# Products of rows with weights over 96 columns instead of 128 in a graph network kernel

## The chip, the cores and the metric

The kernel runs on one core of one Trainium2 chip. The metric is the time of one execution on the device in microseconds (us); less is better. The time before the change is the median of 3 runs.

## What is computed

The input is a graph of N = 100,000 nodes with 96 features each (`x`) and 25,000 directed edges (`src`, `dst`, sorted by `dst`), with 4 features for each edge. Four graph layers follow one another, each with a residual and a layer norm:

```python
x = layernorm(x + L0(x))   # three graph convolutions, ReLU between them
x = layernorm(x + L1(x))   # graph attention with one head, then tanh
x = layernorm(x + L2(x))   # MLPs of nodes, edges and messages, each with batch norm
x = layernorm(x + L3(x))   # mean over neighbours, one hop and two hops, half and half
```

A convolution is `segment_sum((x @ W)[src] * norm, dst) + b`, with a self loop at each node. All weights are 96x96 (the message MLP's are three such blocks), all data are fp32.

## The kernel before

**Two kinds of work.** A node without edges into it only passes through a chain of products with weights: the dense path, over all 100,000 nodes, with the features of a node in 96 partitions and the nodes along the columns. The edges are worked on apart. They are padded to 25,088, and lie in 196 tiles of 128. Four tiles (TG = 4) are a group, so there are 49 groups, in 7 iterations (NI) of 7 (NJ). The result of the edge path is scattered over the dense result at the end.

**Engines.** Each engine has its own program, and semaphores tie them together. All five meet at a barrier after each stage. The stages, in order of time, with their first microsecond in the profile: preparation (0), emlp with tab_put (79), dense1 with tab_get and copy beside it (330), source (1208), conv1 (1770), conv2 (2085), conv3 (2598), att (3153), soft (3654), gat (3708), mlp (4157), norm1 (4317), msg (4331), norm2 (4848), join (4858), source3 (5203), hop1 (5356), final alone (5940), hop2 (6180).

**The dense chain** (`chain_pe_step` and its fellows for the other engines) takes a turn of 2000 nodes, as 4 chunks (c) of 4 blocks of 125 nodes. In source the chunks are 4 times 128 source rows of edges. A turn is 11 steps, run with chunks 0 and 1 half a turn ahead of chunks 2 and 3. On TensorE: step 0 and 1 are products with W1 and W2, weights stationary, 500 columns; step 2, for each block, is a product with `cent` and one with `W3C`, added up in PSUM, where the block's data are the stationary operand (125 columns loaded) and the weights stream through; step 4 and 8 transpose; step 5 is a product with `W["G"]` in the form of step 2; step 9 is one of 500 columns again. There are 23 turns in dense1, 13 in source, and 27 that lie beside the groups of conv2, conv3 and att, the last of them alone.

**The end turns** (`end_pe_turn`) take 4 products of 500 columns with `WN`, then, for each of the 16 blocks, one with `cent` and one with `AN`, data stationary. There are 13 turns in source3 and 50 in final. Of these, 28 lie beside the groups of hop1 and 22 alone.

**The groups** of a convolution: `seg` multiplies the gathered rows (stationary, 96 columns loaded) with a 0/1 matrix of 128 columns; DVE adds the carry (`add_carry`); `rows_` multiplies the result (128 columns loaded) with the weights. msg and join have three such products for each tile, added up in PSUM.

**The padding.** The tiles of weights (`W`, `WM`, `WM3`, `W3C`, `AN`, `AM`, `cent`) are 128 columns wide. The weights fill the first 96 (D), the rest holds zeros. A tile's product fills 128 of the 512 columns of a PSUM bank, and the readers take 96 of them:

```python
def rows_bank(j):
    return ps[:, OB + j % 2].rearrange("p (t f) -> p t f", t=TG)[:, :, 0:D]
```

In the trace each fp32 product is two weight loads (LDWEIGHTS, row PEld) and two matmuls (PE).

Of the kernel before, what the change touches and what calls it, by code (L numbers as in the profile page):

```python
# [13 lines left out]
P = 128  # L14
N, D = 100000, 96
# [4 lines left out]
GW = TG * P  # L20
# [26 lines left out]
def build(nc, a):  # L47
# [5 lines left out]
    with ExitStack() as ctx:  # L53
# [29 lines left out]
        ps = ctx.enter_context(nc.psum_tensor("ps", [P, 8, 512], F32))  # L83
        ZB, OB, DB = 0, 2, 4
# [3 lines left out]
        cent = sb("cent", [D, P])  # L88
        W = {k: sb(f"W{k}", [D + 1, P]) for k in "123GI"}
        WN = sb("WN", [D + 1, D])  # L90
        WE = sb("WE", [DE + 2, D + 2])
        WM = sb("WM", [D, 3, P])
        WM3 = sb("WM3", [D + 2, P])
# [370 lines left out]
        def conv_pe(p):  # L464
            pe = nc.tensor
            pe.sem_inc(S("seg"), NJ)
            rhs = p["W"]

            def seg(i, j):
                g, b = i * NJ + j, j % 2  # L470
                pe.wait_ge(S("S"), at(p, "S", g + 1))
                if p.get("m"):
                    pe.wait_ge(S(f"m{j}"), at(p, f"m{j}", (i + 1) * 16))
                else:
                    pe.wait_ge(S(f"g{j}"), at(p, f"g{j}", (i + 1) * (16 * TG)))
                if p["own"]:
                    pe.wait_ge(S(f"s{j}"), at(p, f"s{j}", (i + 1) * 16))
                    pe.wait_ge(S("D"), at(p, "D", g + 1))
                pe.wait_ge(S("z"), at(p, "z", before(i, j) * TG))
                for t in range(TG):  # L480
                    o = ps[0:D, ZB + b, t * P:(t + 1) * P]
                    ins = pe.matmul(o, ringG[:, j, t], Sm[:, b, t], start=True, stop=not p["own"])  # L482
                    if p["own"]:
                        ins = pe.matmul(o, ringS[:, j, t], Dg[:, b, t], start=False, stop=True)  # L484
                ins.then_inc(S("seg"), 1)


            bank_read = {"relu": "out", "plain": "out", "tanh": "th"}.get(p["tail"], "y")

            def rows_(i, j):  # L490
                g, b = i * NJ + j, j % 2
                pe.wait_ge(S("z"), at(p, "z", (g + 1) * TG))
                pe.wait_ge(S(bank_read), at(p, bank_read, before(i, j)))
                for t in range(TG):
                    ins = pe.matmul(ps[:, OB + b, t * P:(t + 1) * P], zT[:, b, t * P:(t + 1) * P], rhs[:],  # L495
                                    start=True, stop=True)
                ins.then_inc(S("cv"), 1)

            with pe.Fori(0, NI) as i:
                def group(j):  # L500
                    if j + 1 < NJ:
                        seg(i, j + 1)
                    rows_(i, j)
                seg(i, 0)
                spread(p["beside"], i, p["dense_pe"], group)
# [348 lines left out]
        def msg_pe(p):  # L854
            pe = nc.tensor
            pe.sem_inc(S("seg"), NJ)

            def turned(i, j):
                g = i * NJ + j
                pe.wait_ge(S(f"g{j}"), at(p, f"g{j}", (i + 1) * (16 * TG * 2)))  # L860
                pe.wait_ge(S(f"m{j}"), at(p, f"m{j}", (i + 1) * 16))
                pe.wait_ge(S("y"), at(p, "y", g))
                pe.wait_ge(S("th"), at(p, "th", g))
                for t in range(TG):
                    pe.transpose(ps[0:D, DB, t * P:(t + 1) * P], ringG[:, j, t], ident[:])
                for t in range(TG):
                    pe.transpose(ps[0:D, DB + 1, t * P:(t + 1) * P], ringS[:, j, t], ident[:])
                pe.matmul(ps[0:D + 2, DB + 2, 0:GW], WE[:], aux[:, j], start=True, stop=True).then_inc(S("D"), 1)

            def message(i, j):  # L870
                g = i * NJ + j
                pe.wait_ge(S("y"), at(p, "y", g + 1))
                pe.wait_ge(S("th"), at(p, "th", g + 1))
                pe.wait_ge(S("u"), at(p, "u", before(i, j)))
                for t in range(TG):
                    o = ps[:, OB + j % 2, t * P:(t + 1) * P]
                    e = slice(t * P, (t + 1) * P)
                    pe.matmul(o, xsT[:, e], WM[:, 0], start=True, stop=False)
                    pe.matmul(o, xdT[:, e], WM[:, 1], start=False, stop=False)
                    ins = pe.matmul(o, heT[:, e], WM3[:], start=False, stop=True)  # L880
                ins.then_inc(S("cv"), 1)

            def seg(i, j):
                g, b = i * NJ + j, j % 2
                pe.wait_ge(S("S"), at(p, "S", g + 1))
                pe.wait_ge(S("u"), at(p, "u", g + 1))
                pe.wait_ge(S("z"), at(p, "z", before(i, j) * TG))
                for t in range(TG):
                    ins = pe.matmul(ps[0:D, ZB + b, t * P:(t + 1) * P], ringO[:, j, t], Sm[:, b, t],
                                    start=True, stop=True)  # L890
                ins.then_inc(S("seg"), 1)

            with pe.Fori(0, NI) as i:
                turned(i, 0)
                for j in range(NJ):
                    message(i, j)
                    if j + 1 < NJ:
                        turned(i, j + 1)
                    seg(i, j)
# [62 lines left out]
        def join_buf(b):  # L962
            return (wc, wq)[b][0:D, 0:3 * GW].rearrange("p (k e) -> p k e", k=3)
# [29 lines left out]
        def join_pe(p):  # L993
            pe = nc.tensor
            with pe.Fori(0, NI) as i:
                for j in range(NJ):
                    g = i * NJ + j
                    for r in "mrs":
                        pe.wait_ge(S(f"{r}{j}"), at(p, f"{r}{j}", (i + 1) * 16))
                    pe.wait_ge(S("y"), at(p, "y", before(i, j)))  # L1000
                    for t in range(TG):
                        o = ps[:, OB + j % 2, t * P:(t + 1) * P]
                        e = slice(t * P, (t + 1) * P)
                        pe.matmul(o, join_buf(j % 2)[:, 0, e], cent[:], start=True, stop=False)
                        pe.matmul(o, join_buf(j % 2)[:, 1, e], AN[0:D], start=False, stop=False)
                        ins = pe.matmul(o, (wc, wq)[j % 2][0:D + 2, 2 * GW + t * P:2 * GW + (t + 1) * P], AM[:],
                                        start=False, stop=True)
                    ins.then_inc(S("cv"), 1)

# [150 lines left out]
        def part(buf, p, c, q, rows_=D):  # L1160

            return buf[0:rows_, c * p["turn"] // CH + q * p["sub"]:c * p["turn"] // CH + (q + 1) * p["sub"]]
# [109 lines left out]
        def chain_pe_step(p, i, step, cs):  # L1272
            pe = nc.tensor
            n = p["sub"]
            for c in cs:
# [21 lines left out]
                    pe.matmul(bank(p, c), W["2"][0:D, 0:D], cols(wh, p, c), start=True, stop=True).then_inc(R("p2"), 1)  # L1297
                if step == 2:
                    for q in range(CR):
                        o = ps[0:n, DB + c, q * P:(q + 1) * P]  # L1300
                        pe.matmul(o, part(wx, p, c, q), cent[:], start=True, stop=False)  # L1301
                        ins = pe.matmul(o, part(wh, p, c, q, D + 1), W3C[:], start=False, stop=True)  # L1302
                    ins.then_inc(R("p3"), 1)
                if step == 4:
                    pe.wait_ge(R("x1"), dat(p, "x1", g))
# [3 lines left out]
                if step == 5:  # L1309
                    pe.wait_ge(R("e1"), dat(p, "e1", g))  # L1310
                    for q in range(CR):
                        ins = pe.matmul(ps[0:n, DB + c, q * P:(q + 1) * P], part(w1, p, c, q, D + 1), W["G"][:],  # L1312
                                        start=True, stop=True)
                    ins.then_inc(R("pg"), 1)
                if step == 8:
# [207 lines left out]
        def end_pe_turn(p, i, between):  # L1523
            pe = nc.tensor
            for c in range(CH):
                pe.wait_ge(R(f"ld{c}"), dat(p, f"ld{c}", (i + 1) * 16))
                pe.wait_ge(R("y"), dat(p, "y", i * CH + c + 1 - CH))
                pe.matmul(bank(p, c), WN[0:D], cols(w2, p, c), start=True, stop=True).then_inc(R("pn"), 1)  # L1528
            between(0)
            for c in range(CH):  # L1530
                pe.wait_ge(R("rn"), dat(p, "rn", i * CH + c + 1))
                for q in range(CR):
                    o = ps[0:p["sub"], DB + c, q * P:(q + 1) * P]
                    pe.matmul(o, part(w2, p, c, q), cent[:], start=True, stop=False)  # L1534
                    ins = pe.matmul(o, part(wh, p, c, q, D + 1), AN[:], start=False, stop=True)  # L1535
                ins.then_inc(R("p3"), 1)
            between(1)

# [672 lines left out]
```

## Time and profile before

| | |
|---|---|
| median of 3 runs | 6757.35 us (6742.31 to 6758.72) |
| profiled execution, its own time | 6729.37 us |
| its span, first to last instruction | 6727.4 us |
| mean granted TensorE clock | 0.812 |
| products in it (matmul records) | 24,634 |
| DMA | 592.18 MB, 88 GB/s |

The profile is of one execution. Its times are in us from its first instruction, unless marked ns. Engines: PE is TensorE's matmuls, PEld its weight loads, DVE VectorE, ACT ScalarE, POOL GpSimd, SP SyncE. L1535 is line 1535 of the kernel. In `ps<-AN,wh 97*125 97x128` the stationary operand has 97 partitions and 125 columns, the streamed one 97 partitions and 128 columns. The granted clock is 1.00 at 2.4 GHz and 0.50 at 1.2 GHz, and in between where a stretch has both. Matmuls are pipelined, so the duration of one is longer than the distance to the next.

### The profile page before, as it was taken

What the parts mean: (1) busy time and instruction counts of PE and PEld (TensorE: products, weight loads), DVE (VectorE), ACT (ScalarE), POOL (GpSimd) and SP (SyncE); (2) the same over time, 40 slices, a digit from 0 to 9 for tenths busy, and PEclk for the clock granted to TensorE, in tenths of its full rate; (3) what the DMA queues carried; (4) which work ended last, traced back from release to release, by engine and by line L of the source; (5) the groups of instructions that cost most, each with busy time, mean ns of one, the idle gap of its engine ahead of it and who ended that gap; (6) DMA issues with size and microseconds to landing.
All of it is one profiled execution on the core that took longest, in us unless ns stands there. A gap on an engine that the chain in (4) does not pass through costs nothing. (4 is left out here: it accounts for less than half of the span.)

```text
span 6727.4 us, 99356 instructions
## 1 busy us (share of the span) xinstructions
PE 4490.5 (67%) x24634; PEld 3458.2 (51%) x24634; DVE 3549.3 (53%) x12439; ACT 2409.4 (36%) x5319; POOL 2302.9 (34%) x2356
## 2 busy tenths in 40 slices
PE   4157777777766776776776445577765987897332
PEld 1035555555565665555554444366555666676332
DVE  1035555455555556777875665244433455444654
ACT  3135565444433444444454444322100433343000
POOL 2757777000003343333630000177500033301777
PEclk9999999888788888888788667777766988898555
DMA  1011444233343233333431223522243433345432
GB/s 41 2 42 42 118 120 120 92 113 113 101 107 84 79 79 86 86 88 95 123 95 30 73 67 79 137 60 59 59 116 107 128 113 109 109 125 125 75 69 55
DMA packets 772425, 592.18 MB, mean 88 GB/s; under 512 B 585867, under 2 KB 711226, under 8 KB 772112
## 3 DMA queue, kind: packets, MB, share of 16 engines
q1 hardware_dynamic: 696976, 495.39, 26.0%
q0 software_dynamic: 75264, 95.01, 7.4%
q14 instruction: 153, 1.25, 0.1%
q8 instruction: 32, 0.52, 0.0%
HBM read 326.23 MB, written 265.75 MB: 88 GB/s over the span
## 5 line engine op out<-in xcount | busy, mean ns | idle before, releaser
L336 POOL DMA_INDIRECT ringG<-T,stg x980 | 964.7, 984 | 3493.4 <-DVE stg L345 3202.1
L482 PE MATMUL ps<-Sm,ringG 128*96 128x128 f32 x2352 | 528.9, 339 | 803.9 <-DVE Sm L364 267.3
L482 PEld LDWEIGHTS ps<-Sm,ringG 128*96 128x96 f32 x2352 | 401.0, 210 | 880.7 <-issue 812.9
L384 DVE SCALAR_TENSOR_TENSOR zT<-cm,zT,ps 96x128 f32<-96x128 f32 x1372 | 471.8, 344 | 445.1 <-PE ps L484 210.2
L1301 PE MATMUL ps<-cent,wx 96*125 96x128 f32 (+1 forms) x2016 | 458.1, 313 | 85.0 <-DVE wh L1379 85.0
L1286 PE MATMUL ps<-wx,W 96*96 96x500 f32 (+1 forms) x504 | 273.5, 660 | 258.1 <-DMA wx<-in_xT 199.3
L1302 PE MATMUL ps<-W3C,wh 97*125 97x128 f32 (+1 forms) x2016 | 444.9, 307 | 0.0
L1301 PEld LDWEIGHTS ps<-cent,wx 96*125 96x125 f32 (+1 forms) x2016 | 363.0, 224 | 150.6 <-DVE wh L1379 150.6
L531 ACT ACTIVATE sdv<-mv,epsc 128x4 f32<-128x4 f32 x196 | 58.2, 297 | 1013.2 <-DVE mv L421 1012.7
L1388 DVE TENSOR_TENSOR wq<-wq,wc 125x384 f32<-125x384 f32 (+1 forms) x252 | 131.7, 557 | 540.8 <-ACT wq L1351 540.8
L1572 DVE TENSOR_REDUCE dss<-wq 125x4 f32<-125x384 f32 (+1 forms) x252 | 139.4, 553 | 475.0 <-ACT wq L1555 475.0
L1535 PE MATMUL ps<-AN,wh 97*125 97x128 f32 (+1 forms) x2016 | 386.0, 272 | 0.0
L1534 PE MATMUL ps<-cent,w 96*125 96x128 f32 (+1 forms) x2016 | 386.0, 272 | 0.0
L484 PE MATMUL ps<-Dg,ringS 128*96 128x128 f32 x1568 | 366.9, 323 | 0.0
L1302 PEld LDWEIGHTS ps<-W3C,wh 97*125 97x125 f32 (+1 forms) x2016 | 360.1, 222 | 0.0
L364 DVE TENSOR_SCALAR Sm<-lidB,lid,wE 128x128 f32 x1176 | 325.6, 348 | 52.5 <-issue 49.0
L1028 POOL DMA_INDIRECT ringG<-TN,stg x196 | 194.8, 994 | 389.1 <-DVE stg L345 313.9
L1297 PE MATMUL ps<-wh,W 96*96 96x500 f32 (+1 forms) x504 | 266.7, 646 | 89.8 <-ACT wh L1332 89.8
L1332 ACT ACTIVATE wh<-ps,col 96x500 f32<-96x500 f32 (+1 forms) x252 | 161.3, 675 | 439.2 <-PE ps L1286 439.0
L1312 PE MATMUL ps<-WG,w 97*125 97x128 f32 (+1 forms) x2016 | 288.2, 303 | 40.1 <-ACT w L1348 39.7
L1534 PEld LDWEIGHTS ps<-cent,w 96*125 96x125 f32 (+1 forms) x2016 | 302.7, 187 | 17.3 <-issue 17.3
L1535 PEld LDWEIGHTS ps<-AN,wh 97*125 97x125 f32 (+1 forms) x2016 | 299.9, 187 | 0.0
(333 smaller groups left out, 10853.4 us busy)
## 6 DMA issues: line engine op xcount, KB each, us to landing
ringS<-T SPq DMA_DIRECT2D x294, 192.0 KB
T<-ringO SPq DMA_DIRECT2D x245, 192.0 KB, 2.2
wx<-in_xT SPq DMA_DIRECT2D x200, 187.5 KB
X2T<-w SPq DMA_DIRECT2D x200, 187.5 KB
w<-X2T SPq DMA_DIRECT2D x200, 187.5 KB
out_x<-wc SPq DMA_DIRECT2D x200, 187.5 KB
T<-ringS SPq DMA_DIRECT2D x104, 192.0 KB
T<-wc SPq DMA_DIRECT2D x104, 192.0 KB, 1.9
```

The lines of the kernel that those rows point to most:

```text
L336: pool.indirect_dma_start(ring[:, j, t, :], None, table, bass.IndirectOffsetOnAxis(ap=stg[:, k, TG * j + t:TG * j + t + 1], axis=0)).then_ ...
L364: ins = dve.tensor_scalar(Sm[:, j % 2, t], lidB[:, ds(tile * P, P)], lid[:, ds(tile, 1)], w[:, ds(tile, 1)], ALU.is_equal, ALU.mult)
L384: dve.scalar_tensor_tensor(out=zT[0:D, b, t * P:(t + 1) * P], in0=cm[:, t], scalar=before_, in1=ps[0:D, ZB + b, t * P:(t + 1) * P], op0=AL ...
L482: ins = pe.matmul(o, ringG[:, j, t], Sm[:, b, t], start=True, stop=not p["own"])
L484: ins = pe.matmul(o, ringS[:, j, t], Dg[:, b, t], start=False, stop=True)
L1286: pe.matmul(bank(p, c), W["1"][0:D, 0:D], cols(wx, p, c), start=True, stop=True).then_inc(R("p1"), 1)
L1297: pe.matmul(bank(p, c), W["2"][0:D, 0:D], cols(wh, p, c), start=True, stop=True).then_inc(R("p2"), 1)
L1301: pe.matmul(o, part(wx, p, c, q), cent[:], start=True, stop=False)
L1302: ins = pe.matmul(o, part(wh, p, c, q, D + 1), W3C[:], start=False, stop=True)
L1312: ins = pe.matmul(ps[0:n, DB + c, q * P:(q + 1) * P], part(w1, p, c, q, D + 1), W["G"][:], start=True, stop=True)
L1534: pe.matmul(o, part(w2, p, c, q), cent[:], start=True, stop=False)
L1535: ins = pe.matmul(o, part(wh, p, c, q, D + 1), AN[:], start=False, stop=True)
```

## The change

The products that have the data stationary and the weights streamed take the first 96 columns of the weights and write 96 columns of PSUM, in `rows_` (L495), msg (L878 to L880), join (L1004 to L1006), the chain's steps 2 and 5 (L1301, L1302, L1312) and the end turns (L1534, L1535). The width of a tile in the bank stays 128, and so do the loads.

```diff
--- before.py
+++ after.py
@@ -492,7 +492,7 @@
                 pe.wait_ge(S("z"), at(p, "z", (g + 1) * TG))
                 pe.wait_ge(S(bank_read), at(p, bank_read, before(i, j)))
                 for t in range(TG):
-                    ins = pe.matmul(ps[:, OB + b, t * P:(t + 1) * P], zT[:, b, t * P:(t + 1) * P], rhs[:],
+                    ins = pe.matmul(ps[:, OB + b, t * P:t * P + D], zT[:, b, t * P:(t + 1) * P], rhs[:, 0:D],
                                     start=True, stop=True)
                 ins.then_inc(S("cv"), 1)
 
@@ -873,11 +873,11 @@
                 pe.wait_ge(S("th"), at(p, "th", g + 1))
                 pe.wait_ge(S("u"), at(p, "u", before(i, j)))
                 for t in range(TG):
-                    o = ps[:, OB + j % 2, t * P:(t + 1) * P]
+                    o = ps[:, OB + j % 2, t * P:t * P + D]
                     e = slice(t * P, (t + 1) * P)
-                    pe.matmul(o, xsT[:, e], WM[:, 0], start=True, stop=False)
-                    pe.matmul(o, xdT[:, e], WM[:, 1], start=False, stop=False)
-                    ins = pe.matmul(o, heT[:, e], WM3[:], start=False, stop=True)
+                    pe.matmul(o, xsT[:, e], WM[:, 0, 0:D], start=True, stop=False)
+                    pe.matmul(o, xdT[:, e], WM[:, 1, 0:D], start=False, stop=False)
+                    ins = pe.matmul(o, heT[:, e], WM3[:, 0:D], start=False, stop=True)
                 ins.then_inc(S("cv"), 1)
 
             def seg(i, j):
@@ -999,11 +999,11 @@
                         pe.wait_ge(S(f"{r}{j}"), at(p, f"{r}{j}", (i + 1) * 16))
                     pe.wait_ge(S("y"), at(p, "y", before(i, j)))
                     for t in range(TG):
-                        o = ps[:, OB + j % 2, t * P:(t + 1) * P]
+                        o = ps[:, OB + j % 2, t * P:t * P + D]
                         e = slice(t * P, (t + 1) * P)
-                        pe.matmul(o, join_buf(j % 2)[:, 0, e], cent[:], start=True, stop=False)
-                        pe.matmul(o, join_buf(j % 2)[:, 1, e], AN[0:D], start=False, stop=False)
-                        ins = pe.matmul(o, (wc, wq)[j % 2][0:D + 2, 2 * GW + t * P:2 * GW + (t + 1) * P], AM[:],
+                        pe.matmul(o, join_buf(j % 2)[:, 0, e], cent[:, 0:D], start=True, stop=False)
+                        pe.matmul(o, join_buf(j % 2)[:, 1, e], AN[0:D, 0:D], start=False, stop=False)
+                        ins = pe.matmul(o, (wc, wq)[j % 2][0:D + 2, 2 * GW + t * P:2 * GW + (t + 1) * P], AM[:, 0:D],
                                         start=False, stop=True)
                     ins.then_inc(S("cv"), 1)
 
@@ -1297,9 +1297,9 @@
                     pe.matmul(bank(p, c), W["2"][0:D, 0:D], cols(wh, p, c), start=True, stop=True).then_inc(R("p2"), 1)
                 if step == 2:
                     for q in range(CR):
-                        o = ps[0:n, DB + c, q * P:(q + 1) * P]
-                        pe.matmul(o, part(wx, p, c, q), cent[:], start=True, stop=False)
-                        ins = pe.matmul(o, part(wh, p, c, q, D + 1), W3C[:], start=False, stop=True)
+                        o = ps[0:n, DB + c, q * P:q * P + D]
+                        pe.matmul(o, part(wx, p, c, q), cent[:, 0:D], start=True, stop=False)
+                        ins = pe.matmul(o, part(wh, p, c, q, D + 1), W3C[:, 0:D], start=False, stop=True)
                     ins.then_inc(R("p3"), 1)
                 if step == 4:
                     pe.wait_ge(R("x1"), dat(p, "x1", g))
@@ -1309,7 +1309,7 @@
                 if step == 5:
                     pe.wait_ge(R("e1"), dat(p, "e1", g))
                     for q in range(CR):
-                        ins = pe.matmul(ps[0:n, DB + c, q * P:(q + 1) * P], part(w1, p, c, q, D + 1), W["G"][:],
+                        ins = pe.matmul(ps[0:n, DB + c, q * P:q * P + D], part(w1, p, c, q, D + 1), W["G"][:, 0:D],
                                         start=True, stop=True)
                     ins.then_inc(R("pg"), 1)
                 if step == 8:
@@ -1530,9 +1530,9 @@
             for c in range(CH):
                 pe.wait_ge(R("rn"), dat(p, "rn", i * CH + c + 1))
                 for q in range(CR):
-                    o = ps[0:p["sub"], DB + c, q * P:(q + 1) * P]
-                    pe.matmul(o, part(w2, p, c, q), cent[:], start=True, stop=False)
-                    ins = pe.matmul(o, part(wh, p, c, q, D + 1), AN[:], start=False, stop=True)
+                    o = ps[0:p["sub"], DB + c, q * P:q * P + D]
+                    pe.matmul(o, part(w2, p, c, q), cent[:, 0:D], start=True, stop=False)
+                    ins = pe.matmul(o, part(wh, p, c, q, D + 1), AN[:, 0:D], start=False, stop=True)
                 ins.then_inc(R("p3"), 1)
             between(1)
 
```

## Rows read from the trace of the kernel before

**Rows 1.** The page: busy us of each engine (share of the span) xinstructions.

```profile
PE 4490.5 (67%) x24634; PEld 3458.2 (51%) x24634; DVE 3549.3 (53%) x12439; ACT 2409.4 (36%) x5319; POOL 2302.9 (34%) x2356
```

**Rows 2.** Stages: us, busy PE PEld DVE ACT POOL, clock, DMA, GB/s.

```profile
600.00:1208.20 608.20, 469.11 (x2560) 323.17 (x2558) 339.66 (x1347) 357.27 (x755) 419.30 (x439) 0.92 0.40 106
1208.20:1769.60 561.40, 439.83 (x2500) 323.11 (x2498) 293.93 (x1040) 252.50 (x476) 0.00 (x0) 0.83 0.33 109
...
2597.50:3152.80 555.30, 386.05 (x2240) 313.05 (x2240) 420.94 (x1675) 233.26 (x567) 190.81 (x196) 0.82 0.34 89
...
3707.60:4157.80 450.20, 221.90 (x1176) 210.31 (x1176) 284.40 (x1125) 204.34 (x378) 0.00 (x0) 0.69 0.25 64
...
4331.20:4847.70 516.50, 387.00 (x2058) 305.13 (x2058) 237.68 (x622) 102.50 (x196) 380.58 (x392) 0.77 0.22 57
...
4858.20:5202.80 344.60, 209.20 (x1176) 202.11 (x1176) 135.86 (x683) 14.57 (x49) 0.00 (x0) 0.69 0.41 111
...
5356.20:5940.00 583.80, 463.53 (x2807) 363.25 (x2808) 286.66 (x795) 179.56 (x387) 191.00 (x196) 0.83 0.38 108
5940.00:6179.60 239.60, 233.03 (x1579) 180.54 (x1577) 104.77 (x264) 117.97 (x262) 0.00 (x0) 1.00 0.45 138
6179.60:6727.40 547.80, 176.89 (x784) 163.31 (x784) 318.35 (x1208) 14.57 (x49) 394.10 (x392) 0.55 0.42 69
```

**Rows 3.** The chain that ended last, within the final stage, by line.

```profile
by line: PE ps L1535 28.0%; PE ps L1534 27.9%; PE ps L1528 22.8%; DMA w<-X2T 7.0%; DVE wc L1579 4.4%; ACT wq L1555 3.7%; issue 3.1%; DVE dss L1572 1.6%; DVE drs L1576 1.4%; SPq L1492 0.1%; SPq L1503 0.0%
```

**Rows 4.** Timeline of PE, full clock: start us, us, line, tiles; 21 lines apart.

```profile
5377.13 0.38 PE L1534 MATMUL ps<-cent,w 96*125 96x128 f32 x2
...
5381.76 0.38 PE L1535 MATMUL ps<-AN,wh 97*125 97x128 f32 x2
```

**Rows 5.** Timeline of PE in source: transposes, whose data stand as weights.

```profile
1354.45 0.49 PE L1293 MATMUL ps<-ident,wh 96*128 96x96 f32 x4
```

**Rows 6.** Three lines by source: duration ns min/median/max, first and last start us.

```profile
L1293 PEld LDWEIGHTS ps<-ident,wh x416: 137/141/230, 1221.7 to 1752.9; 96*128 96x128 f32 x139
L1293 PE MATMUL ps<-ident,wh x416: 243/246/368, 1222.6 to 1753.0; 96*128 96x96 f32 x139
...
L1535 PEld LDWEIGHTS ps<-AN,wh x2016: 185/188/192, 5215.0 to 6177.1; 97*125 97x125 f32 x146, 97*128 97x128 f32 x38
...
L1794 PEld LDWEIGHTS ps<-wt,attB x4: 333/333/333, 46.3 to 46.9; 96*128 96x128 f32 x4
```

**Rows 7.** Timeline of the preparation, half clock.

```profile
46.27 0.97 PEld L1794 LDWEIGHTS ps<-wt,attB 96*128 96x128 f32 x4
46.48 1.00 PE L1794 MATMUL ps<-wt,attB 96*128 96x96 f32 x4
```

**Rows 8.** Timeline of PE in join: a burst at half clock and the next.

```profile
4893.97 0.79 PE L1004 MATMUL ps<-cent,wq 96*128 96x128 f32 x2 [5.32 <-DMA wq<-AGG]
4894.56 0.64 PE L1005 MATMUL ps<-AN,wq 96*128 96x128 f32 x2
...
4899.25 0.64 PE L1004 MATMUL ps<-cent,wc 96*128 96x128 f32 x2
...
4901.78 0.39 PE L1005 MATMUL ps<-AN,wc 96*128 96x128 f32 x2
4902.00 0.39 PE L1006 MATMUL ps<-AM,wc 98*128 98x128 f32 x2
```

**Rows 9.** Timeline of norm2: loads with matmuls of one column.

```profile
4849.84 2.64 PEld L1962 LDWEIGHTS ps<-ones,acc 128*96 128x96 f32 x16 [4.66 <-SPq L189]
```

**Rows 10.** Busy time of single turns of dense1 and of source.

```profile
970.50:1002.20 31.70, 26.04 (x153) 17.52 (x153) 19.36 (x78) 20.37 (x45) 24.04 (x26) 1.00 0.43 113
1002.20:1041.60 39.40, 29.14 (x153) 20.63 (x153) 19.60 (x78) 21.84 (x46) 29.95 (x32) 0.87 0.48 128
...
1363.40:1401.60 38.20, 29.21 (x192) 22.45 (x192) 22.57 (x80) 18.97 (x37) 0.00 (x0) 0.95 0.37 123
1651.00:1697.80 46.80, 38.54 (x192) 27.37 (x192) 22.69 (x80) 19.45 (x37) 0.00 (x0) 0.72 0.30 100
```

## The prediction

> **What bounds the kernel now.** The page comes first: TensorE (PE) is the busiest engine with 67% of the span, its weight loads (PEld) stand at 51%, VectorE (DVE) at 53% [rows 1]. That is an average over stages, so the table by stage comes next [rows 2]. In it the reader is to see three kinds of stage. In final, and in source3, which runs the same turns, PE is busy nearly all of the time (97%). In the stages with a dense chain (dense1, source and conv3 stand there; conv2 and att are alike) it is busy 70 to 78%, and chains of short waits between PE, ScalarE (ACT) and DVE fill the rest. In msg and hop2, GpSimd (POOL) issues gathers or scatters for 381 and 394 us, with pauses between them, so I take it as the bound there. The last chain of the final stage lies to 56% on the two lines of this change, L1534 and L1535, and to 23% on L1528, which the change leaves alone [rows 3]. The same table has a column for TensorE's granted clock. It has two levels, 1.2 and 2.4 GHz, and its mean is 1.00 in final, 0.83 in source, 0.69 in join and 0.55 in hop2: it follows how much PE works.
>
> **What the change does to one product.** Each product is two loads and two matmuls in the trace. The edit leaves every load (the 125 or 128 data rows of a tile) as it is and shortens the matmul from 128 columns to 96. All depends on which of the two sets the pace.
>
> At full clock, 42 matmuls of 125-column loads and 128 matmul columns follow each other from 5377.13 to 5381.76 us: 4630 / 42 = 110 ns each [rows 4]. A matmul of 96 columns alone can go faster: four transposes take 0.49 us, and with a last one of 246 ns that is (490 - 246) / 3 = 81 ns each [rows 5, 6]. This is the lower bound. It is not the nearest row, because transposes load their data differently: their load of 128 columns has a duration of 141 ns, while an ordinary one of 125 columns has 188 [rows 6].
>
> The nearest row is in the preparation, at half clock. There four ordinary loads of 128 columns, each with a matmul of 96 columns, which is exactly the shape after the change, take 0.97 us; a single one lasts 333 ns, so they start (970 - 333) / 3 = 212 ns apart [rows 6, 7]. The shape of before has 22 matmuls from 4894.56 to 4899.25 us at half clock: 4690 / 22 = 213 ns [rows 8]. So at half clock the matmul's 32 columns give nothing: the load sets 213 ns. A third row confirms it: 16 loads of 96 columns with matmuls of one single column still take 2.64 us, at most 165 ns each [rows 9]. From [rows 7] a loaded column costs 212 / 128 = 1.66 ns. At full clock that should be half, 0.83 ns, or 104 ns for 125 columns and 106 for 128. The gain is therefore between 0 and 6 ns of the 110, with 29 ns as the far bound of the transposes. I take 2 ns at full clock, because the spacing in [rows 4] already is a few ns above 104, whatever adds them. At half clock 125 columns give 213 - 207 = at most 6 ns, and I put nothing down for it.
>
> The Trainium skill has both rules on one page, "TensorE: Matmul & The Clock Gate". Its section "Part 2: What happens when you issue a matmul" says that throughput is purely the streamed columns, which would make the spacing 96/128 of 110, 83 ns. Its sections "Back-to-back issue gap" and "LDWEIGHTS (loading the stationary operand)" speak against the change: load and matmul together set the spacing, and a load takes time by its columns. The trace at half clock agrees with the second.
>
> What is saved besides is the end of each burst: its last matmul has 32 columns less. That is 110 - 81 = 29 ns at full clock [rows 4, 5] for whoever waits for the burst, twice that at half.
>
> **The gain, summed.** (1) source3 and final: 63 turns of 64 matmuls, 4032 x 2 ns = 8 us, and one burst end a turn, 63 x 29 ns = 2 us. (2) The dense chain: 63 turns with 96 changed matmuls in 8 bursts, 96 x 2 + 8 x 29 = 424 ns a turn, 27 us, of which I count half, as PE waits for others in a fourth of the time and others for it: 13 us. (3) The groups of conv1 to conv3, gat, hop1, hop2, msg and join: 8 x 49 = 392 bursts x 29 to 58 ns = 11 to 23 us; hop2 and msg are held by POOL, the others partly, so 7 us. Sum: 30 us. Bounds: 0 if load and waits cover all, 60 if everything lies on the path. No DMA, no wait and no instruction is added or moved; the 32 unwritten columns of each bank were never read.
>
> **What the change costs: the clock.** After the change PE streams fewer columns in the same time, since the loads hold the spacing. How the clock goes with PE's work, stage against stage [rows 2]: final has 233.0 / 239.6 = 0.97 busy and 1.00, hop2 176.9 / 547.8 = 0.32 and 0.55. That is 0.45 / 0.65 = 0.69 of clock for each unit of busy share; msg (0.75, 0.77), join (0.61, 0.69) and source (0.78, 0.83) lie near that line. In join it can be watched: PE idles 5.32 us, runs a burst of 24 at half clock, and only within the next one, begun without a pause, the pairs come closer, from 426 to 220 ns [rows 8]. With gaps between the matmuls such rises should be rarer or later.
>
> A turn of the dense chain streams 24 x 500 + 64 x 125 + 96 x 128 = 32,288 columns; 96 x 32 = 3,072 go, 9.5%. At 77% busy this is 0.073 of streaming less, and x 0.69 = 0.05 of clock. The price of clock: turns of dense1 last 31.7 us at 1.00 and 39.4 us at 0.87, turns of source 38.2 at 0.95 and 46.8 at 0.72 [rows 10]. That is 59 and 37 us for one whole unit; part of the first is the stall that lowered the clock, and 31.7 us for a stage that only stretches is the lower end. I take 37: 0.05 x 37 x 63 turns = 117 us, of which two thirds, 78 us, because in conv3 DVE (421 of 555 us) is no less busy than PE.
>
> The other stages, each by share of columns removed x busy share x 0.69, over its clock, times its length: join (25%) 52 us, msg (11%) 38, gat (8%) 18, conv1, whose groups are like gat's, as much again, hop1 (16%) 61. Those are upper ends for stages held by PE alone. join waits for DMAs, msg for POOL, and gat and conv1 for ACT and DVE, so I take a third of the first four, 42 us, and 10 us for hop1, whose unchanged 500-column products follow each stall. source3, final and hop2 stay (they are at one end of the clock already). Sum: 130 us; bounds 0 and 117 + 187 = 304.
>
> **The forecast.** The profiled execution took 6729.4 us (2.0 us around its span of 6727.4), 28 us under the median of 6757.35; the difference is carried over to the median. 6757 - 30 + 130 = 6857 us. Its own range is 6785 (half the cost, all of the gain) to 7000.
>
> **Rivals.**
> 1. The clock does not mind: the loads keep PE busy enough. For it: nothing shows what the chip counts; PEld runs beside PE all the time [rows 2]. Against it: in [rows 2] join has PEld busy 59% of its time and a clock of only 0.69, but that is no clean test. The time is then 6757 - 30 = 6727 (6697 to 6757), the other side of my forecast; it decides if the stages' clocks of [rows 2] come back within 0.01. The skill's page, section "Part 1: The HAM clock gate (the "warmup" mystery)", says that a block watches how busy PE is and that low activity halves the clock; whether a load counts decides between this rival and the forecast.
> 2. The matmuls set the spacing, 81 ns at full clock, as the transposes do. 4032 x 29 = 117 us in source3, final and hop1; 63 x 96 x 29 ns = 175 us in the chain, half of it 88; 15 us in groups. 6757 - 220 = 6537. Against it stands [rows 7].
> 3. Gain and loss cancel: the clock falls by a fifth of what I put down. 6757 within 20 us.
>
> **Chances.** Forecast 0.60, rival 1 0.22, rival 2 0.05, rival 3 0.13. About 0.3% (20 us) can be told from no change. Slower by more: 0.58. Same: 0.13 + a quarter of rival 1 + the forecast's edge = 0.20. Faster: 0.22. The range runs from inside rival 1 to near the forecast's end, 6715 to 6985; rival 2, the fast quarter of rival 1 and the far end of the forecast are left out, together below 0.2.
>
> **What would show each step.** Spacing of L1534 and L1535 in final: 108 ns (81 says rival 2), and a turn there 10.9 us before and 10.7 to 10.8 after. Mean clock 0.812 falls to about 0.77, with join, source and att falling most; a clock of 0.81 says rival 1. dense1's turns at 1.00 are 0.2 to 0.4 us shorter, and fewer of them are at 1.00. hop2 and msg keep their lengths. If msg grows by more than 40 us, POOL does not hold it, and the forecast is too low.

## The result, and the profile after

The change made the kernel slower: 6884.12 us (median of 4 runs, 6870.74 to 6903.3) against 6755.15 us for the kernel before (4 runs, 6742.31 to 6758.72). The ratio is 1.0197, with a 95% interval of 1.0169 to 1.0224, that is +129 us. The profiled execution of after took 6870.74 us, with a span of 6868.8 and a mean granted clock of 0.748 (0.812 before). Instructions and DMA bytes are the same.

The page's line of busy time of after answers to [rows 1]:

```profile
PE 4787.7 (70%) x24634; PEld 3695.5 (54%) x24634; DVE 3550.6 (52%) x12439; ACT 2410.9 (35%) x5319; POOL 2298.6 (33%) x2356
```

PE streams a good part fewer columns and is busy 297 us longer. The busy time of DVE, ACT and POOL is unchanged: only TensorE runs slower. The next view gives the stages of after, cut at their barriers: dense1, source, conv1, conv2, conv3, att, gat, msg, join, source3, and the last three together. It answers to [rows 2].

```profile
374.70:1213.40 838.70, 661.42 (x3496) 449.17 (x3496) 460.75 (x1830) 483.83 (x1023) 562.36 (x588) 0.91 0.33 90
1213.40:1845.10 631.70, 514.78 (x2496) 364.10 (x2496) 294.51 (x1040) 251.86 (x468) 0.00 (x0) 0.69 0.29 97
1845.10:2171.20 326.10, 229.66 (x1316) 210.03 (x1316) 163.69 (x490) 97.71 (x278) 0.00 (x0) 0.75 0.37 95
2171.20:2685.50 514.30, 401.73 (x2240) 333.01 (x2240) 290.35 (x988) 223.54 (x553) 187.54 (x196) 0.78 0.30 77
2685.50:3258.00 572.50, 415.98 (x2240) 345.38 (x2240) 422.19 (x1679) 234.24 (x567) 186.40 (x196) 0.74 0.33 87
3258.00:3767.10 509.10, 392.32 (x1836) 260.42 (x1836) 379.51 (x1250) 261.77 (x546) 206.41 (x196) 0.79 0.34 93
3815.30:4270.50 455.20, 227.84 (x1176) 217.90 (x1176) 285.88 (x1130) 204.28 (x378) 0.00 (x0) 0.60 0.25 64
...
4443.70:4970.40 526.70, 458.29 (x2058) 369.47 (x2058) 238.16 (x625) 102.47 (x196) 381.84 (x392) 0.61 0.21 56
4976.90:5352.00 375.10, 258.39 (x1176) 252.73 (x1176) 138.58 (x689) 14.58 (x49) 0.00 (x0) 0.50 0.38 103
5352.00:5504.80 152.80, 144.07 (x936) 109.07 (x936) 62.16 (x156) 70.77 (x156) 0.00 (x0) 0.96 0.41 134
5504.80:6868.80 1364.00, 869.93 (x5168) 700.17 (x5168) 709.26 (x2265) 311.56 (x698) 583.32 (x588) 0.74 0.40 98
```

The same cut through before gives this comparison (us from barrier to barrier, and granted clock):

| stage | before | after | difference |
|---|---|---|---|
| dense1 | 837.0 at 0.93 | 838.7 at 0.91 | +2 |
| source | 560.1 at 0.83 | 631.7 at 0.69 | +72 |
| conv1 | 316.1 at 0.81 | 326.1 at 0.75 | +10 |
| conv2, conv3, att | 1569.6 at 0.85, 0.82, 0.84 | 1595.9 at 0.78, 0.74, 0.79 | +26 |
| gat, mlp | 616.1 | 621.0 | +5 |
| msg | 519.5 at 0.77 | 526.7 at 0.61 | +7 |
| join | 350.0 at 0.69 | 375.1 at 0.50 | +25 |
| source3 | 152.4 at 0.97 | 152.8 at 0.96 | 0 |
| hop1, final, hop2 | 1368.8 | 1364.0 | -5 |

The sum is +142 on the two spans, which differ by 141. That is 12 more than the +129 of the medians: the profiled execution of before (6729.37 us) was quicker than all four timed ones. Half of the sum lies in source. Counted in the two traces, the granted clock falls 23 times in source in both kernels, but it is at its lower level for 194 us before and for 389 us after: it does not fall more often, it comes back later. No stage with a clock near 1 lost anything. msg's row shows a stage that has room: PE is busy 458 us instead of 387, the clock falls by 0.16, and the stage is only 7 us longer. PE's wait for gathered rows there (L865) shrinks from 109.5 to 48.1 us.

At full clock the spacing is as follows, in the timeline of PE in final of after (start, us, count of matmuls; this answers to [rows 4]):

```profile
6107.89 0.36 PE L1534 MATMUL ps<-cent,w 96*125 96x96 f32 x2
6108.08 0.38 PE L1535 MATMUL ps<-AN,wh 97*125 97x96 f32 x2
...
6114.63 0.38 PE L1535 MATMUL ps<-AN,wh 97*125 97x96 f32 x2
...
6118.63 0.35 PE L1534 MATMUL ps<-cent,w 96*125 96x96 f32 x2
```

From 6108.08 to 6114.63 lie 60 matmuls: 6550 / 60 = 109 ns each, against 110. A turn lasts 6118.63 - 6107.89 = 10.7 us. The chain that ended last within final still has the two lines in front, with 58%; L1528 went from 23% to 20% [rows 3]:

```profile
by line: PE ps L1535 29.3%; PE ps L1534 29.0%; PE ps L1528 20.1%; DMA w<-X2T 6.7%; DVE wc L1579 4.5%; ACT wq L1555 4.0%; issue 3.2%; DVE dss L1572 1.7%; DVE drs L1576 1.4%; SPq L1492 0.1%; SPq L1503 0.0%
```

In join, the timeline of after shows two bursts without a pause, to be read beside [rows 8]:

```profile
5015.85 0.73 PE L1004 MATMUL ps<-cent,wq 96*128 96x96 f32 x2 [3.07 <-DMA wq<-LINE]
5016.38 0.63 PE L1005 MATMUL ps<-AN,wq 96*128 96x96 f32 x2
...
5020.64 0.64 PE L1006 MATMUL ps<-AM,wq 98*128 98x96 f32 x2
5021.16 0.74 PE L1004 MATMUL ps<-cent,wc 96*128 96x96 f32 x2
...
5025.96 0.63 PE L1006 MATMUL ps<-AM,wc 98*128 98x96 f32 x2
```

The spacing at half clock is (5020.64 - 5016.38) / 20 = 213 ns, that of before. But the rise that [rows 8] showed in the second burst does not come: both bursts run at half clock to their end. The stage's clock is 0.50, so it comes nowhere in the stage.

Single turns of after, one of dense1 and two of source (to [rows 10]):

```profile
759.40:791.00 31.60, 25.88 (x152) 17.37 (x152) 19.30 (x78) 20.36 (x45) 23.98 (x26) 1.00 0.41 113
1476.50:1528.20 51.70, 44.35 (x193) 32.30 (x193) 22.76 (x80) 19.63 (x37) 0.00 (x0) 0.60 0.27 91
1575.20:1620.00 44.80, 36.00 (x192) 24.95 (x192) 22.49 (x80) 19.19 (x37) 0.00 (x0) 0.77 0.32 105
```

A turn of dense1 at full clock is 0.1 us shorter than before. The turns of source are 44.8 to 53.4 us long, where [rows 10] had 38.2 and 46.8. How that comes about is seen in PE's timeline. In before, the clock falls just behind the 2 us wait for L1405 and is half in the burst of step 5. About 14 us later it is back, in the middle of the next steps (L1297: 1.92 us for two products at half clock, 1.02 at full):

```profile
1672.85 1.10 PE L1307 MATMUL ps<-ident,wc 128*96 128x128 f32 x8 [2.16 <-DVE wc L1405]
1674.18 3.73 PE L1312 MATMUL ps<-WG,w 97*128 97x128 f32 x16 [0.22 <-ACT w L1348]
...
1685.82 1.92 PE L1297 MATMUL ps<-wh,W 96*96 96x512 f32 x2
...
1688.05 1.02 PE L1297 MATMUL ps<-wh,W 96*96 96x512 f32 x2
```

In after, in a turn where the clock fell at 1477 us, the same steps stay at half clock, step 2 and the next step 5 with them, and full clock is back only at 1518 us:

```profile
1487.60 1.92 PE L1297 MATMUL ps<-wh,W 96*96 96x512 f32 x2
...
1492.30 0.64 PE L1301 MATMUL ps<-cent,wx 96*128 96x96 f32 x2
...
1504.91 3.73 PE L1312 MATMUL ps<-WG,w 97*128 97x96 f32 x16
...
1518.48 1.02 PE L1297 MATMUL ps<-wh,W 96*96 96x512 f32 x2
```

### The profile page after: what moved, and what is told of

It reads as the page before. It is cut to its first block and busy times, and to the rows that moved or that the text cites. A ratio compares the mean times of both kernels' runs of the same rounds, so it can differ in the third digit from the quotient of the medians.

```text
span 6868.8 us, 99356 instructions
## 1 busy us (share of the span) xinstructions
PE 4787.7 (70%) x24634; PEld 3695.5 (54%) x24634; DVE 3550.6 (52%) x12439; ACT 2410.9 (35%) x5319; POOL 2298.6 (33%) x2356
## 5 line engine op out<-in xcount | busy, mean ns | idle before, releaser
L482 PE MATMUL ps<-Sm,ringG 128*96 128x128 f32 x2352 | 551.4, 350 | 788.5 <-DVE Sm L364 275.2
L482 PEld LDWEIGHTS ps<-Sm,ringG 128*96 128x96 f32 x2352 | 421.5, 220 | 869.0 <-issue 795.1
L1301 PE MATMUL ps<-cent,wx 96*125 96x96 f32 (+1 forms) x2016 | 484.6, 330 | 73.3 <-DVE wh L1379 73.3
L1302 PE MATMUL ps<-W3C,wh 97*125 97x96 f32 (+1 forms) x2016 | 480.1, 328 | 0.0
L1286 PE MATMUL ps<-wx,W 96*96 96x500 f32 (+1 forms) x504 | 301.5, 718 | 254.9 <-DMA wx<-in_xT 197.2
L1301 PEld LDWEIGHTS ps<-cent,wx 96*125 96x125 f32 (+1 forms) x2016 | 392.3, 242 | 137.9 <-DVE wh L1379 137.9
L1302 PEld LDWEIGHTS ps<-W3C,wh 97*125 97x125 f32 (+1 forms) x2016 | 394.9, 243 | 0.0
L1535 PE MATMUL ps<-AN,wh 97*125 97x96 f32 (+1 forms) x2016 | 385.9, 273 | 0.0
L1534 PE MATMUL ps<-cent,w 96*125 96x96 f32 (+1 forms) x2016 | 384.9, 273 | 0.0
L364 DVE TENSOR_SCALAR Sm<-lidB,lid,wE 128x128 f32 x1176 | 326.8, 349 | 51.6 <-issue 48.1
L1297 PE MATMUL ps<-wh,W 96*96 96x500 f32 (+1 forms) x504 | 285.1, 684 | 92.7 <-ACT wh L1332 92.7
L1312 PE MATMUL ps<-WG,w 97*125 97x96 f32 (+1 forms) x2016 | 290.6, 305 | 34.5 <-ACT w L1348 34.5
L1534 PEld LDWEIGHTS ps<-cent,w 96*125 96x125 f32 (+1 forms) x2016 | 304.7, 189 | 17.8 <-issue 17.8
L1323 PE MATMUL ps<-w,WN 97*96 97x500 f32 x400 | 246.7, 749 | 88.5 <-DVE w L1398 88.4
```

The lines of the kernel that those rows point to most:

```text
L364: ins = dve.tensor_scalar(Sm[:, j % 2, t], lidB[:, ds(tile * P, P)], lid[:, ds(tile, 1)], w[:, ds(tile, 1)], ALU.is_equal, ALU.mult)
L1286: pe.matmul(bank(p, c), W["1"][0:D, 0:D], cols(wx, p, c), start=True, stop=True).then_inc(R("p1"), 1)
L1301: pe.matmul(o, part(wx, p, c, q), cent[:, 0:D], start=True, stop=False)
L1302: ins = pe.matmul(o, part(wh, p, c, q, D + 1), W3C[:, 0:D], start=False, stop=True)
L1312: ins = pe.matmul(ps[0:n, DB + c, q * P:q * P + D], part(w1, p, c, q, D + 1), W["G"][:, 0:D], start=True, stop=True)
L1534: pe.matmul(o, part(w2, p, c, q), cent[:, 0:D], start=True, stop=False)
```

## The experiments

Four theories were held against each other. A: the loads set the spacing, and the loss is TensorE's clock, which comes back later because the narrow matmuls behind wide loads stream more sparsely. B: a narrower matmul costs something by itself, everywhere. C: the lower clock only goes along with waits that have another cause. D: something else than the load holds the 109 ns. Each kernel was timed beside the kernel before on the same chip, and differences are between these two medians (before: 6737.57 to 6755.51). The ratio with its interval is estimated from the same runs and can differ from that of the medians by 0.1%. Stage lengths come from one execution each.

**The end turns alone**, before with only the hunk of L1534 and L1535.

> Only the end turns (L1534, L1535) stream 96 columns, all else is the kernel before. Theory A (the loads set the spacing, and the loss comes from a clock that rises later after stalls in the stages that are not dense): final and source3 keep a clock of 1.00 and 0.97, their matmuls go from 110 to 109 ns apart, and the whole moves by 0 to -10 us, mean clock 0.80 to 0.82. Theory B (a narrower matmul costs something wherever it stands, whatever the clock, and the lower clock only follows from the waits): final, source3 and hop1 hold 4032 of the 14,784 changed matmuls, so they bring 27% of the loss, +35 us.

Measured: 6737.87 us, ratio 0.9973 (0.996 to 0.9986), -18 us. hop1, final and hop2 together fell from 1368.8 to 1355.8 us. The sign is A's, the size above its bound of 10. B had put +35 us here: two lines of narrow matmuls cost nothing where the clock is high, so B, as a cost everywhere, falls. Most of the gain is in hop1, whose clock is 0.83: from its first to its last product of L482 it is 538.9 us long where before has 549.4.

**The dense chain alone**, before with only the hunks of L1301, L1302 and L1312.

> Only the dense chain (L1301, L1302, L1312) streams 96 columns. Theory A: the stages source, dense1, conv2, conv3 and att lose what they lost with the whole change or a little less, +80 to +95 us, most of it (+70) in source; gat, msg, join are back at 454, 520 and 350 us; mean clock about 0.78. Theory B: 6048 of 14,784 changed matmuls, 41% of the loss, +53 us, in all chain stages by turns: 13 of 63 turns, so +11 us in source.

Measured: 6835.92 us, +80 us, ratio 1.0117 (1.01 to 1.0134), clock 0.786. Its source and, unchanged in their code, msg and join:

```profile
1211.20:1828.00 616.80, 496.40 (x2496) 347.83 (x2496) 294.06 (x1040) 251.00 (x468) 0.00 (x0) 0.72 0.30 100
4424.30:4949.60 525.30, 386.56 (x2058) 311.57 (x2058) 238.57 (x625) 102.50 (x196) 382.67 (x392) 0.77 0.23 56
4956.00:5301.40 345.40, 201.46 (x1176) 194.86 (x1176) 138.56 (x689) 14.56 (x49) 0.00 (x0) 0.71 0.42 112
```

The sum is A's, at the lower end of 80 to 95 (B had +53 us, 11 of it in source), but source took 57 us more than in before and not 70.

**The groups alone**, after with chain and end turns back at 128 columns.

> Only the products of the groups (L495), of msg (L878 to L880) and of join (L1004 to L1006) stream 96 columns. Theory A: join +25 us at a clock of 0.50, msg +7, conv1 +10, gat +1, conv2 and conv3 +5 each, source unchanged at 560 us; in all +40 to +55 us. Theory B: 4704 of 14,784 changed matmuls, 32% of the loss, +41 us, of which conv1, conv2, conv3, gat, hop1 and hop2 have half.

Measured: 6791.1 us, +36 us, ratio 1.0041 (1.0027 to 1.0055). That is below A's 40 to 55 us, and not far from B's 41; the stages decide, not the sum. source has the code of before here:

```profile
1214.50:1798.10 583.60, 461.63 (x2496) 337.77 (x2496) 294.13 (x1040) 250.71 (x468) 0.00 (x0) 0.79 0.31 105
4366.90:4893.90 527.00, 461.85 (x2059) 372.34 (x2058) 237.86 (x625) 102.52 (x196) 379.71 (x392) 0.61 0.23 56
4900.30:5277.00 376.70, 257.63 (x1176) 252.57 (x1176) 138.61 (x689) 14.56 (x49) 0.00 (x0) 0.50 0.38 103
```

Chain and groups each carry a loss of their own. join is 375 to 377 us at clock 0.50 with narrow products and 345 to 350 at 0.69 or 0.71 with wide ones, whatever the chain does. msg is 525 to 527 us in both kernels, at 0.77 and at 0.61, though the first has msg's code of before: its 7 us are not shown to be the change's. The three parts add up to -18 + 80 + 36 = 98 us against the 129 of the whole (by the ratios 89 against 133). The rest isn't settled. One place for some of it is source, whose length differs between profiles with the same code there. With the chain of before and no filler it is 560 to 584 us in five profiles, about 572 in the mean. With the chain of after it is 632 us in after, 617 with the chain alone and 605 in after with filler in join (the run below). So the 72 us of the table are the two ends of a spread; the means are some 46 us apart.

**Only step 5 wide**: after with L1312 back at 128 columns.

> The changed kernel with only L1312 (step 5, the product with the weights of the attention) back at 128 columns. In source this product is the first dense work after the long pause of each turn. Theory A: the clock rises in or behind it again, source comes back from 632 to 565 to 580 us and its clock from 0.69 to about 0.80; the whole is 50 to 65 us faster than the changed kernel. Theory B: L1312 is a third of the chain's changed matmuls, so a third of source's 72 us and of the chain's rest comes back, 25 to 30 us in all.

Measured: 6823.28 us, +68 us, ratio 1.0104 (1.0083 to 1.0126), 61 us less than after. Its source:

```profile
1213.90:1776.80 562.90, 441.33 (x2496) 326.62 (x2496) 294.80 (x1040) 250.12 (x468) 0.00 (x0) 0.82 0.32 109
```

A had 50 to 65 us and hit; B had 25 to 30. With one of three narrow lines wide again, source is back among the lengths of before. The line is step 5, two bursts of 16 matmuls in each turn, which follow on the wait behind which the clock falls. Whether this line alone, narrow among wide ones, would bring the loss wasn't run.

**Filler in source**, for the whole change and for before. Two products of zeros go ahead of the wait of step 4, into PE's idle time:

```diff
+                    if p["rows_in"] and c % 2 == 0:
+                        for _ in range(2):
+                            pe.matmul(ps[0:D, OB, 0:500], ident[0:D, 0:D], zero[0:D, 0:500], start=True, stop=True)
                     pe.wait_ge(R("x1"), dat(p, "x1", g))
```

> The changed kernel with filler in the pause of each turn of source: two products of 96x96 with 500 columns of zeros, into a PSUM bank that nobody reads there, ahead of the wait of step 4 for chunks 0 and 2 (4 matmul records, 1.7 us at full clock, 26 times in all; nothing computed changes). Theory A (the clock falls and stays down for want of streamed columns): with more work on PE the stage gets shorter, from 632 to 540 to 585 us, clock from 0.69 to above 0.85; the whole 50 to 90 us faster than the changed kernel. Theory C (the lower clock only accompanies the waits; the time is lost otherwise): the filler delays PE, source takes 632 to 675 us.

Measured for after with filler: 6811.47 us, ratio 1.0095 (1.0069 to 1.0121), source:

```profile
1217.90:1786.60 568.70, 483.00 (x2600) 330.45 (x2600) 291.99 (x1040) 248.49 (x468) 0.00 (x0) 0.83 0.32 108
```

The time is in A's range; the clock, which A had above 0.85, is not.

> The kernel before with the same filler in source. Theory A: its source falls from 1.00 too, once or twice a turn; with the filler the clock there goes from 0.83 to above 0.93 and the stage from 560 to between 510 and 550 us, the whole 10 to 50 us faster than before. Theory C: 0 to 44 us slower.

Measured for before with filler: 6695.67 us, ratio 0.9934 (0.9912 to 0.9955), source:

```profile
1209.90:1731.70 521.80, 435.08 (x2600) 303.08 (x2600) 292.12 (x1040) 247.11 (x468) 0.00 (x0) 0.93 0.35 118
```

This separates A from C. PE gets 104 more matmuls and nobody a wait less, and the stage is 63 and 38 us shorter, with its clock 0.14 and 0.10 higher. Both lengths are outside the spread of source between profiles, and the whole of before with filler is 46 us faster. In C, added work could only cost.

**Loads of 96 columns**, before with end turns that load and stream 96 columns. It leaves out part of the computation: the last 29 or 32 rows of each block.

```diff
-                    o = ps[0:p["sub"], DB + c, q * P:(q + 1) * P]
-                    pe.matmul(o, part(w2, p, c, q), cent[:], start=True, stop=False)
-                    ins = pe.matmul(o, part(wh, p, c, q, D + 1), AN[:], start=False, stop=True)
+                    o = ps[0:D, DB + c, q * P:q * P + D]
+                    pe.matmul(o, part(w2, p, c, q)[:, 0:D], cent[:, 0:D], start=True, stop=False)
+                    ins = pe.matmul(o, part(wh, p, c, q, D + 1)[:, 0:D], AN[:, 0:D], start=False, stop=True)
```

> The kernel before with end turns that load only 96 of the 125 or 128 data rows of a block and stream 96 columns (the last rows of each block are left out of the computation, their output is what lay there). Theory A: with a shorter load both sides allow 80 ns, so L1534 and L1535 stand 82 to 84 ns apart against 109 in e1_end; a turn of final goes from 10.8 to 9.0 to 9.4 us, the whole is 70 to 105 us faster than before. Theory D (something else, as the issue of the pair or the switch of operands, holds 109 ns): 109 ns as in e1_end, the whole 0.3% faster than before.

Measured: 6668.46 us, -73 us, ratio 0.9898 (0.9868 to 0.9927); source3 129.9 us instead of 152.4. The timeline in final:

```profile
6004.63 0.34 PE L1535 MATMUL ps<-AN,wh 97*96 97x96 f32 x2
...
6005.82 0.34 PE L1534 MATMUL ps<-cent,w 96*96 96x96 f32 x2
```

1190 / 14 = 85 ns, where A had 82 to 84. The streamed width is that of after, only the load is narrower, and the spacing falls from 109 to 85 ns. D falls.

**The whole change at 112 columns** (`D` becomes 112 in every changed slice).

> The whole change with 112 columns instead of 96. Loads unchanged, so the spacing is 109 to 112 ns at full clock in both theories. Theory A: less streaming is lost (half as much), so the clock lies between 0.745 and 0.812 and the time between: 6775 to 6840 us, source between 565 and 615 us. Theory B (a matmul narrower than its load costs by itself): as at 96 columns, 6880 us.

Measured: 6869.95 us, ratio 1.0192 (1.0164 to 1.0219), as bad as 96 columns. source and join:

```profile
1216.80:1843.10 626.30, 510.19 (x2496) 369.41 (x2496) 295.05 (x1040) 252.02 (x468) 0.00 (x0) 0.70 0.29 98
4963.70:5339.60 375.90, 258.37 (x1176) 252.68 (x1176) 138.62 (x689) 14.57 (x49) 0.00 (x0) 0.50 0.38 103
```

A's number missed: it had 6775 to 6840 us. The loss does not go with the columns taken away; half of them cost all of it. This is the number that B gave (6880 us). B as a cost everywhere is out by the end turns and by step 5, but a part of it stands: where the clock is not held at its upper level, being narrower than the load at all may be what counts, not by how much. Loads and matmuls narrowed together in such a stage would test it, and were not run.

**The end turns and the filler together**, on the kernel before.

> The kernel before with the end turns at 96 columns (as in e1_end) and the filler in source (as in e6_fill_before); all else at 128 columns. If the two act in different stages and by themselves, their times add: source 515 to 530 us, final with hop1 and hop2 13 us shorter, in all 0.8 to 1.0% faster than before (6680 to 6700 us). If the gain of e1_end was only the spread between programs, 0.5 to 0.7%.

Measured: 6675.79 us, ratio 0.9908 (0.9886 to 0.993): the fastest version that computes everything, 62 us below before, a little below the range in microseconds. The two alone gave 18 and 46, so they add; source is 524.9 us long.

**Filler in join**, on after and on before. Two products of 500 columns of zeros follow each burst:

```diff
                     ins.then_inc(S("cv"), 1)
+                    for _ in range(2):
+                        pe.matmul(ps[0:D, DB, 0:500], ident[0:D, 0:D], zero[0:D, 0:500], start=True, stop=True)
```

> The changed kernel with filler in join: after each burst of 24 matmuls two products of 500 columns of zeros into a bank that nobody reads there. Theory A: join's clock stood at 0.50 for the whole stage because its bursts at half clock never stream densely enough; the filler follows each burst without a gap, so the clock rises again, above 0.60, and join takes 345 to 375 us against 375, though PE has 49 x 1.7 us (83 us) more to do. Theory C: the clock stays at 0.50, or rises and gives nothing, and join takes 380 to 440 us, as the filler delays the bursts.

Measured on after: 6916.78 us, ratio 1.0261 (1.0228 to 1.0294). join is 71 us longer than in after, where A had it at 345 to 375 us and at a clock above 0.60: A missed, and C's 380 to 440 was passed too. Its stage, and part of PE's timeline:

```profile
4953.80:5399.60 445.80, 389.38 (x1372) 285.79 (x1372) 138.41 (x689) 14.57 (x49) 0.00 (x0) 0.54 0.32 87
```

```profile
5098.12 3.54 PE L1010 MATMUL ps<-zero,ident 96*96 96x500 f32 x4
5101.45 0.58 PE L1004 MATMUL ps<-cent,wq 96*128 96x96 f32 x2
...
5106.10 0.63 PE L1006 MATMUL ps<-AM,wq 98*128 98x96 f32 x2
5106.52 3.54 PE L1010 MATMUL ps<-zero,ident 96*96 96x500 f32 x4
5109.85 0.58 PE L1004 MATMUL ps<-cent,wc 96*128 96x96 f32 x2
```

> The control of e10_join_fill: the same filler in join, in the kernel before, whose bursts stream 128 columns. Theory A, mended by e10 (at half clock PE may be busy without a gap and still not rise, if the loads hold the matmuls apart; with 128 columns they do not): join's clock is above 0.85 and the stage takes 340 to 375 us, at least 70 us less than the 446 of e10. Theory C (the filler's own time is what join paid in e10): clock near 0.69 or lower and 430 us or more.

Measured on before: 6753.17 us, ratio 1.001 (0.9992 to 1.0028), no change. The same two views:

```profile
4879.30:5228.70 349.40, 255.82 (x1372) 194.85 (x1372) 138.50 (x689) 14.57 (x49) 0.00 (x0) 0.84 0.41 111
```

```profile
5052.86 0.48 PE L1004 MATMUL ps<-cent,wq 96*128 96x128 f32 x2 [2.44 <-DMA wq<-AGG]
...
5056.18 0.63 PE L1004 MATMUL ps<-cent,wq 96*128 96x128 f32 x2
5056.61 0.59 PE L1005 MATMUL ps<-AN,wq 96*128 96x128 f32 x2
5057.03 0.39 PE L1006 MATMUL ps<-AM,wq 98*128 98x128 f32 x2
5057.26 1.84 PE L1010 MATMUL ps<-zero,ident 96*96 96x500 f32 x4
```

This pair is the cleanest of the study: in this stage the loads, the filler and the DMAs are the same, and only the streamed width differs. With 128 columns the clock drops inside the burst shown and is back before the burst ends, and the stage takes 349.4 us at 0.84 (A's mended range, with 0.85; C, with 430 us or more, falls). With 96 columns PE works on without a gap in the stretch shown, a product's pair taking 0.43 us and the filler 3.54 instead of 1.84, and the stage takes 445.8 us at 0.54. PE is busy 87% of the slow one and 73% of the fast one. The fast one gained nothing by its clock, though: without filler the same stage took 350.0 us at 0.69. PE still waits for DMAs there, 134 us without the filler and 89 with it.

## Why the prediction was right, and where its steps missed

**The spacing.** Right: the loads set it. 109 ns at full clock against the 108 I gave, 213 ns unchanged at half clock where 128 columns are loaded. The loads of 96 columns showed the cause directly, with 85 ns. So the term was 1 ns a matmul and not 2. Rival 2 (81 ns, 6537 us) is out. In sentences of its own: the rule of the Trainium skill, "TensorE: Matmul & The Clock Gate", section "Part 2: What happens when you issue a matmul", that throughput is the streamed columns would have given 83 ns by an estimate (96/128 of 110), and this trace does not follow it here; its section "LDWEIGHTS (loading the stationary operand)", by which a load takes time by its columns, agrees with the traces (125 columns 109 ns, 96 columns 85 ns).

**The gain.** I put 10 us for the end turns of source3 and final, and 10 us of clock in hop1 against it. Alone they gave 18 us (9 to 27 by the interval). The turn of 10.7 us came as forecast; the cost in hop1 did not show, and the end turns alone made hop1 10 us shorter. In after, where its groups are narrow too, hop1 is 547.3 us by the same measure, 2 us shorter than in before. In dense1, turns at full clock are 0.1 us shorter, not 0.2 to 0.4. What the chain gains without its loss of clock wasn't measured by itself.

**The cost of clock.** The mechanism was right in its main step: stages below full clock lost, by their clock, and those near 1.00 did not. hop1, at 0.83, is the exception. By size the step failed in how it was spread. I had the clock fall in proportion to the columns removed, and gave every turn of the chain the same 1.86 us: 43 us for dense1 and 24 for source, before two thirds were taken. dense1 lost 2 us and source 72, or some 46 by the means of the profiles. (A turn of source has no step 9: 3,072 of its 29,696 columns go, 10.3% and not 9.5%. That is not what it missed by.) dense1's clock went from 0.93 to 0.91 only, perhaps because its turns have the 500-column products of step 9, which source lacks; that reason is argued, not shown. Source got back 69 of its 72 us when one line, L1312, was wide again (631.7 to 562.9 us). That the slope over the busy share was the wrong model is shown by the run at 112 columns: half of the columns, the same loss. In the timelines of source shown above the clock comes back after 14 us, or only behind the next burst of step 5, after 41 us; the loss is made of such steps.

**The rest.** The third for gat, join, msg and conv1, 42 us, stood for 6, 17, 13 and 6 us. The table shows 1 for gat, 25 for join, 7 for msg and 10 for conv1, together 43: a right sum from single terms that were off, which is luck. msg did not grow by more than 40 us. That POOL held it is not shown, with 382 of 527 us busy; PE's wait for the gathered rows took up most. hop1, final and hop2 changed by -5 us together. The mean clock went to 0.748 instead of 0.77.

**The sum.** +129 us was measured and +100 forecast. The two are nearer than the steps. By the table (+142), the chain's stages cost 100 us where I had 78 - 13 = 65, the groups 43 where I had 42 - 7 = 35, the end stages -5 where I had 0, and mlp 4. Inside the chain, with two thirds of 43 and 24, I had 29 for dense1 and 16 for source: one was 27 too high, the other 56 too low. That these partly cancel is luck too. Rival 1 (6727 us) is out by the clocks; rival 3 by the interval. My picture behind all this, that the clock follows how much PE works, needs mending. In join with filler PE had more work and fewer gaps than in after, and its clock stayed near half: 87% busy at 0.54 with 96 columns, 73% busy at 0.84 with 128. What the runs show, in source and in join, is that the streamed width behind an unchanged load decides when the clock comes back. Why it does is open: A's sparser streaming missed the size at 112 columns, and in join with filler it had a rise of the clock that did not come.

The section "Part 1: The HAM clock gate (the "warmup" mystery)" of the same page of the Trainium skill says that the gate goes by how busy PE is. By the busy time of the profile, this pair of join runs does not agree.

## What to carry to other kernels

Before columns are taken off the streamed operand, compare them with the loaded ones: here, with 125 or 128 columns loaded and 128 streamed, the load set the spacing, and the cut gave 1 ns of 110. Then look at the granted clock of each stage: where it is at full speed the small gain stays, where it goes up and down the narrower matmuls can keep it down, and the padding is worth keeping. There, a few wide products of zeros in an idle gap of TensorE can bring more (0.7% here, against 0.3% for the narrow end turns). Measure each place: in join the same filler brought nothing behind wide bursts and cost 71 us behind narrow ones.

## What the runs showed that I had not expected

- 112 columns are as slow as 96 (6869.95 and 6884.12 us), and join takes 375 to 377 us in all five kernels with narrow groups and no filler in join.
- PE can work without a visible gap and stay at half clock: 445.8 us in join with filler, against 349.4 us with the same filler and 128 columns.
- 104 needless matmuls made source 38 us shorter (560.1 to 521.8 us) in the kernel before.
- The length of source varies by up to 24 us between profiles of kernels with the same code there, along with its clock (0.79 to 0.83).
